# Loading the input in six pieces, three of them inside the first attention's steps

**Trace summary.** How to read it: one execution, slowest core, us unless ns; L and a number is a source line. 1 busy time by engine, 2 the same in 40 slices (tenths; PEclk the granted TensorE clock), 3 DMA queues, 4 the chain that set the end, 5 groups by cost and what they waited for, 6 DMA issues and landing times.

```text
span 891.4 us, 20538 instructions
## 1 busy us (share of the span) xinstructions
PE 752.0 (84%) x6134; PEld 539.7 (61%) x6160; DVE 610.3 (68%) x2239; ACT 467.2 (52%) x1116; POOL 440.5 (49%) x573
## 2 busy tenths in 40 slices
PE   3589999998899899966999999999998898999910
PEld 1346666655588788853555555555554687888910
DVE  3446666766467566658788888988886475656657
ACT  3357666665443233332777777777767433333324
POOL 3002454544466566644355556655323465665643
PEclk9999999999799999986999999999999899999965
DMA  7644555552477888754443445344321578787664
GB/s 206 140 98 108 128 138 126 130 130 67 132 204 215 255 248 258 230 166 114 135 124 100 134 137 137 102 138 122 113 75 36 174 212 245 230 252 242 201 177 121
DMA packets 109421, 140.37 MB, mean 157 GB/s; under 512 B 14688, under 2 KB 88544, under 8 KB 106752
## 3 DMA queue, kind: packets, MB, share of 16 engines
q1 hardware_dynamic: 100688, 121.26, 50.2%
q0 software_dynamic: 8640, 17.97, 6.0%
HBM read 101.96 MB, written 35.75 MB: 154 GB/s over the span
## 4 chain that ended last, share of the span: by engine, by line
PE 29%; DVE 11%; issue 4%; ACT 3%; DMA 3%; POOL 2%; SPq 1%; POOLq 0%; DVEq 0%; ACTq 0%
PE attn L1705 6%; PE attn L840 5%; DVE mx L1133 4%; PE max L806 4%; PE score L782 3%; PE score L1695 3%; PE max L1695 3%; PE misc L876 2%; ACT prob L512 1%; PE misc L906 1%; DMA xt<-xs 1%; PE misc L848 1%; POOL rstd L423 1%; DMA ys<-yt,idw 1%; DVE stats L408 1%
## 5 line engine op out<-in xcount | busy, mean ns | idle before, releaser
L1133 DVE TENSOR_REDUCE mx<-max 128x2 f32<-128x512 f32 x352 | 236.3, 682 | 77.3 <-PE max L806 74.3
L512 ACT ACTIVATE prob<-score 128x512 f32<-128x512 f32 x352 | 206.2, 602 | 106.7 <-PE score L782 102.7
L1461 POOL DMA_INDIRECT xs<-row,index x128 | 128.9, 1007 | 140.9 <-ACT prob L512 123.0
L1791 POOL DMA_INDIRECT ys<-yt,idw x142 | 137.3, 967 | 94.1 <-DVE yt L1765 63.1
L806 PE MATMUL max<-kst,qst 72*128 72x256 bf16 (+2 forms) x768 | 139.9, 272 | 18.6 <-DVE mx L1133 16.7
L1705 PE MATMUL attn<-wsl,prob 128*128 128x128 f32 x1136 | 148.2, 280 | 5.7 <-DVE prob L1779 5.2
L1705 PEld LDWEIGHTS attn<-wsl,prob 128*128 128x128 f32 x1136 | 137.2, 194 | 11.9 <-DVE prob L1779 9.7
L782 PE MATMUL score<-qst,kst 74*128 74x256 bf16 (+2 forms) x768 | 135.1, 264 | 2.4 <-DMA qst<-mparts 1.4
L1728 ACT ACTIVATE prob<-score,wsl 128x256 f32<-128x256 f32 (+1 forms) x78 | 35.4, 454 | 173.3 <-PE score L1695 173.0
L840 PE MATMUL attn<-prob,vaug 128*32 128x256 f32 (+1 forms) x1536 | 116.3, 375 | 1.6 <-ACT prob L512 0.7
L806 PEld LDWEIGHTS max<-kst,qst 72*128 72x128 bf16 (+1 forms) x768 | 62.5, 101 | 76.9 <-DVE mx L1133 40.1
(11 more groups left out here) (163 smaller groups left out, 1162.6 us busy)
## 6 DMA issues: line engine op xcount, KB each, us to landing
wsl<-in_wall SPq DMA_DIRECT2D x78, 578.0 KB, 4.5
scr<-parts SPq DMA_DIRECT2D x32, 384.0 KB, 3.0
qst<-scr SPq DMA_DIRECT2D x64, 192.0 KB
kst<-scr SPq DMA_DIRECT2D x16, 576.0 KB
xt<-xs SPq DMA_DIRECT2D x64, 132.0 KB, 3.2
row<-row SPq DMA_DIRECT2D x32, 128.0 KB, 4.5
yg<-ys SPq DMA_DIRECT2D x32, 128.0 KB, 2.8
kst<-scr SPq DMA_DIRECT2D x16, 192.0 KB
```

The costliest lines, as they stand in the source:

```text
L512: nc.scalar.activation(prob[:, g % 2, k, :], pS[(g * NB + k) % 2][:, :], ACT.Exp)\
L1133: nc.vector.tensor_reduce(mx[:, sl[4], a:a + 2 * n - 1:2], pM[(g * NB + k) % 2][:, :].rearrange("p (h w) -> p h w", h=n), axis=AX.X, op=AL ...
L1461: nc.gpsimd.indirect_dma_start(out=xs, out_offset=bass.IndirectOffsetOnAxis(ap=index[:, slot, c, k:k + 1], axis=0), in_=row[:, slot, c, k, ...
L1791: nc.gpsimd.indirect_dma_start(out=ys, out_offset=bass.IndirectOffsetOnAxis(ap=idw[:, k, c, 0:1].bitcast(U32), axis=0), in_=yt[:, k, c, :] ...
```

**Old kernel.**

| what | us |
|---|---|
| median of 3 runs | 891.8 (891.73 to 899.89) |
| profiled execution, its own time | 893.18 |
| its span | 891.4 |
| TensorE matmul busy | 752.0 (84%) |
| VectorE busy | 610.3 (68%) |
| ScalarE busy | 467.2 (52%) |
| GpSimd busy | 440.5 (49%) |

**Computes.**

```python
x = x + attn_a(layernorm(x), w_qkv, w_out, head_scales)   # 8 heads of 16, causal, with a geometric term
x = x + ffn(layernorm(x), Wr, br, W1, b1, W2, b2, gamma, beta)
x = x + attn_b(layernorm(x), Wq, Wk, Wv)                  # 16 heads of 8, not causal
x = x + ffn(layernorm(x), Wr, br, W1, b1, W2, b2, gamma, beta)

# ffn(t): logits = t @ Wr.T + br; top 2, softmax of the two; h = relu(t @ W1[e].T + b1[e])
#         o = h @ W2[e].T + b2[e]; layernorm(t + sum of weight * o) * gamma + beta
```

**Patch.** x comes in six pieces, of 1, 2, 3, 2, 3 and 5 batches. The first three are issued at the start. The other three are issued in the first attention's steps, each behind the write of a batch's parts: pieces 3, 4 and 5 behind batches 0, 1 and 2, the six loads of small weights behind batch 3, and the padding rows in thirds (2, 2 and 3 of 7 tiles) behind batches 4, 5 and 6. The waits count accordingly.

```diff
-FIRST = 3
+PIECES = (0, 1, 3, 6, 8, 11, B)
+LATER = 3
+SPARE_PIECES = 3
...
+        def load_x(piece):
+            lo, hi = PIECES[piece:piece + 2]
+            nc.sync.dma_start(x[:, lo * QC:hi * QC, :],
+                              x_in[lo:hi].rearrange("b (c p) d -> p (b c) d", p=P)).then_inc(s_("x_in"), 16)
+
+        def load_weights():
+            nc.sync.dma_start(wo[:, :], w_o).then_inc(s_("weights_in"), 16)
...
+        def load_spares(lo, hi):
+            nc.sync.dma_start(xs[E * REGION + lo * TILE:E * REGION + hi * TILE, :],
+                              pads[(E + lo) * TILE:(E + hi) * TILE, :]).then_inc(s_("spare_in"), 16)
...
                     nc.sync.dma_start(scr[i2].rearrange("a s p t -> p (a s) t"),
                                  parts[:, i2, :, :, :].rearrange("p a s t -> p (a s) t"))\
                         .then_inc(s_(f"scr_w{i2}"), 16)
+                if not li and isinstance(s, int):
+                    later = b[PROJECT]
+                    if 0 <= later < len(PIECES) - 1 - LATER:
+                        load_x(LATER + later)
+                    if later == len(PIECES) - 1 - LATER:
+                        load_weights()
+                    for i in range(SPARE_PIECES):
+                        if later == len(PIECES) - LATER + i:
+                            load_spares(SPARE * i // SPARE_PIECES, SPARE * (i + 1) // SPARE_PIECES)
...
-                            part = 1 + (b[1] > 0) + (b[1] >= FIRST) if isinstance(s, int) else 3
+                            part = sum(b[1] >= lo for lo in PIECES[:-1]) if isinstance(s, int) else len(PIECES) - 1
                             dve.wait_ge("x_in", 16 * part)
...
-                    sp.wait_ge("spare_in", 16)
+                    sp.wait_ge("spare_in", 16 * SPARE_PIECES)
...
-            load_x(0, 1)
+            load_x(0)
             (the constants)
-            for lo, hi in ((1, FIRST), (FIRST, B)):
-                load_x(lo, hi)
-                if lo == 1:
-                    (the projections' weights wqkv)
-            (wo, wrs, brs, gam, bet, ids; then xs<-pads in one transfer)
+            load_x(1)
+            (the projections' weights wqkv)
+            load_x(2)
```

More of the change, by code:

```diff
@@ L661, in query_rows @@
             return scr[slot][0][0:n].rearrange("s (r h) t -> r s (h t)", h=L["H"])
+        def load_x(piece):
[4 more added lines that the diff above has]
+            nc.sync.dma_start(wo[:, :], w_o).then_inc(s_("weights_in"), 16)
+            nc.sync.dma_start(wrs[:, :], wr).then_inc(s_("weights_in"), 16)
+            nc.sync.dma_start(brs[:, :, :], br.unsqueeze(1).to_broadcast([P, QC, E])).then_inc(s_("weights_in"), 16)
+            nc.sync.dma_start(gam[:, :, :], gamma.unsqueeze(1).to_broadcast([P, QC, P])).then_inc(s_("weights_in"), 16)
+            nc.sync.dma_start(bet[:, :, :], beta.unsqueeze(1).to_broadcast([P, QC, P])).then_inc(s_("weights_in"), 16)
+            nc.sync.dma_start(ids[:, :, :], id_in.rearrange("p (n k) -> p n k", k=2)).then_inc(s_("weights_in"), 16)
+        def load_spares(lo, hi):
+            nc.sync.dma_start(xs[E * REGION + lo * TILE:E * REGION + hi * TILE, :],
+                              pads[(E + lo) * TILE:(E + hi) * TILE, :]).then_inc(s_("spare_in"), 16)
         def sp_attention(sp, li, tiles_done, tiles=None):
@@ L1832, in _ @@
             sp = Waiting(sp, s_)
-            def load_x(lo, hi):
-                nc.sync.dma_start(x[:, lo * QC:hi * QC, :],
-                                  x_in[lo:hi].rearrange("b (c p) d -> p (b c) d", p=P)).then_inc(s_("x_in"), 16)
-            load_x(0, 1)
+            load_x(0)
             nc.sync.dma_start(cst[:, :, :], consts.rearrange("s p c -> p s c")).then_inc(s_("consts_in"), 16)
@@ L1841, in _ @@
             nc.sync.dma_start(cnt[:, :], counts).then_inc(s_("consts_in"), 16)
-            for lo, hi in ((1, FIRST), (FIRST, B)):
-                load_x(lo, hi)
-                if lo == 1:
[L1845 to L1856, removed]
+            load_x(1)
+            nc.sync.dma_start(wqkv[0][:, 1:3, :], w_a.rearrange("p (a c) -> p a c", a=2)).then_inc(s_("proj_in"), 16)
+            nc.sync.dma_start(wqkv[1][:, :, :], w_b.rearrange("p (a c) -> p a c", a=3)).then_inc(s_("proj_in"), 16)
+            load_x(2)
             more = None
```

**Predicted.** In the first 60 us TensorE was taken to wait for data through SyncE's one queue. 3.1 us gained less 1.2 and 0.4 us lost gave 1.5 us, so 891.8 becomes about 890.3 us, between 886.8 and 894.2.

**Outcome.** The kernel now needs 0.7% more time.

The changed kernel takes 900.37 us against 894.31 us before, medians of 42 runs each. The ratio is 1.007, with a 95% interval of 1.005 to 1.009: slower by 0.7%, or 6.06 us, where 890.3 us (886.8 to 894.2), 1.5 us faster, was predicted. Its profiled execution took 899.55 us, with a span of 897.7 us and a mean granted clock of 0.949.

A forecast was written before the change was run, and what follows sets the result against it.

The forecast's parts named there:

- the price of the late loads: First attention's steps: moved loads return between one batch's parts and the next's row maxima and stacks; 1.2 and 0.4 us lost.
- 3.1 us are gained at the start: First write of parts, freed of loads ahead, lands at about 19.1 us; 3.1 of TensorE's 6.27 us stack wait go.
- The last piece of x costs some 2.5 us past the present wait, of which 1.2 us are lost: 640 KB ahead of the first scores' 4 KB transfers costs up to 4.0 us; a 1.80 us stack wait absorbs part.
- The weights take six more issues where SyncE has slack: Weights moved into the first attention's steps: six more SyncE issues in slack; with the padding, 0.4 us lost in all.
- Each third of the padding is mostly hidden: Padding rows in thirds of 308 KB, about 1.9 us each, mostly hidden; with the weights, 0.4 us lost in all.
- The strongest way to a slower time that was named: Late pieces hold up row maxima in each of six steps, about 1 us each, against 3.1 us gained: 894.7 us.

**Why the prediction was wrong.**

The main cause, shown: the late loads stand on SyncE's queue just ahead of two 4 KB transfers of row maxima, for which TensorE's next scores wait. With the change TensorE waits 3.50, 2.77 and 2.26 us for the row maxima of batches 0, 1 and 2; before, no such wait in these steps is longer than 0.74 us. With the same loads issued behind the stack loads (which read the next batch's parts back), in the queue's pause, these waits are at most 0.65 us, and the kernel takes 1.0015 times its time before (0.997 to 1.0061) instead of 1.007 times (1.005 to 1.009). With only the weights and the padding put back to the start it takes 1.001 times (0.9976 to 1.0044).

The step that failed is the price of the late loads. The prediction put it at 1.6 us (1.2 us for x, 0.4 us for weights and padding) against 3.1 us gained at the start. By the time the parts of batch 8 are written (a batch's parts are its split queries and keys; this is the ninth such write of the first attention, used here as a mark), the traces show 8.1 us lost after a gain of 3.2 us, against the trace on which the prediction rested, and 9.7 us lost after a gain of 0.4 us between second traces of both kernels, taken on one chip.

- **"3.1 us are gained at the start": true of the trace it was read from, not of every execution.** In that trace the first write of parts queued 6.0 us behind x, weights and padding, and the first maxima started at 29.26 us; with the change they start at 25.99 us. A second trace of the unchanged kernel has them at 26.25 us already: there the queue had drained in time and the write came back in 3.3 us. How often each of the two happens, and whether the chip has a part in it, is open, for two traces were taken, of one execution each. The run with only x late and the one with the late loads behind the stack loads wrote the parts of batch 8 about 3 us sooner than that first trace (103.75 and 104.41 against 107.18 us) and still were no faster than the unchanged kernel, which speaks for the second trace as the usual one but doesn't show it. By the times the changed kernel lost 6.06 us, between the 4.9 us and the 9.3 us that it lost by the parts of batch 8 against the one trace and the other.
- **"The last piece of x costs some 2.5 us past the present wait, of which 1.2 us are lost": the wait about right, the loss too small.** The wait for the first row maxima was 0.64 us in both traces of before and 3.50 us with the change, 2.9 us more. Between the parts of batches 2 and 3 the change lost 4.4 us against the trace on which the prediction rested (3.2 us ahead, then 1.2 us behind) and 3.0 us against the second; the 1.80 us wait for stacks that was to absorb part of it isn't there in the second. With x alone left late, part came back later: the parts of batch 8 were written 1.5 us after those of the second trace of before (103.75 against 102.29 us). The 4 KB that were issued from 34.80 us were there only at 40.07 us, behind 384 KB of parts and 640 KB of x. The Trainium skill, in "DMA: Bandwidth & Descriptors", "Queues, rings and completion order", says that each DMA engine takes the descriptors of a ring in their order; by that rule a small transfer begins behind a large one that was issued before it on the same queue, and this row agrees.
- **"The weights take six more issues where SyncE has slack": wrong.** SyncE had no slack there. The six issues took from 47.72 to 51.11 us, and the row maxima of batch 1 were issued 3.85 us behind the write of parts; in the two traces of before it was 2.39 and 0.65 us. Once issued, they were used 2.5 us later, as before, so here it was the issuing that cost. TensorE waited 2.77 us, and the step lost 4.2 us against the second trace of before. The slack came later in the step: issued behind the stack loads, from 53.13 to 56.04 us, the weights were done before the next write of parts at 56.54 us.
- **"Each third of the padding is mostly hidden": wrong for the first, right for the other two.** Behind the first third (264 KB; the thirds are 264, 264 and 396 KB, not 308 KB each) TensorE waited 2.26 us and the step lost 2.8 us against the second trace of before; behind the second and the third nothing more was lost. Weights and padding together had been put at 0.4 us; putting them back to the start moved the parts of batch 8 from 112.10 to 103.75 us, 8.35 us.
- **Left out altogether: the clock behind a stall.** A wait was counted as its own length. But behind each of the three stalls TensorE's granted clock was at or near half for about 4 us, with the engine busy. With idle matmuls in the stalls the clock stayed at 1.00 in those stretches, and the parts of batch 5 were written 4.0 us sooner (71.64 against 75.61 us). The unchanged kernel has one such stretch itself (0.57 from 47 to 51 us in its first trace, 0.62 from 38 to 42 us in its second), so two of the three are new. An estimate of the rest, from the second trace of before: 2.9, 2.8 and 1.6 us more of waiting for row maxima, less the 1.0 us that it waits for stacks, are 6.3 us; with the 4.0 us that is about the 9.9 us lost by the parts of batch 5.
- **The strongest way to a slower time that was named had the right mechanism**, row maxima held up by late pieces, but spread it over six steps of about 1 us, for 894.7 us. It was three steps, of 2.9, 4.2 and 2.8 us between the first trace with the change and the second before, and a start that in one of two traces had nothing to give.

Issuing the row maxima ahead of the late loads didn't mend it: their waits fell to 0.66 us and less, but then the stack loads stood behind the 640 KB, TensorE waited 4.17 us for them, and the kernel took 1.008 times its time before (1.0044 to 1.0116).

**What to carry to other kernels.**

On one queue a load that nobody waits for yet isn't free: ask what is issued next behind it and who waits for that, count SyncE's time for each issue as well as the bytes, and put such loads where the queue then stands idle. Here even the best place only brought the time of before back. A gain that rests on when a burst of loads happens to have drained should be read from two traces. A stall can cost more than its length: keeping TensorE busy through three of them brought 4.0 us back here, but two further waits, of 1.89 and 1.27 us, then took more than that.

**What the runs showed of the hardware.**

- The same program's opening loads took different times in its two traces (perhaps on two chips): the 13 batches of x landed 11.0 us after their issue in one trace and 9.1 us in the other, and the issue behind them held SyncE for 6.93 us in one and 4.46 us in the other. The first maxima started 3.0 us apart, at 29.26 and 26.25 us.
- Two 4 KB transfers of row maxima were used 2.5 us after their issue when no large load was issued just ahead of them (38.44 to 40.91 us before, 51.15 to 53.65 us behind the weights), 5.3 us behind 384 KB of parts and 640 KB of x, and 5.2 us behind 264 KB of padding copied from DRAM to DRAM.
- The length of a wait alone didn't tell what the clock did behind it. Behind a wait of 0.64 us, with TensorE busy 2.52 of the 4 us up to 37 us, the second trace of before had 4 us at 0.62; behind one of 0.66 us, in the run with the row maxima issued first, the clock stayed at 1.00. A wait of 1.89 us, with TensorE busy 4.34 of the 4.5 us just ahead of it, was followed by 7 us at 0.53, longer than the stretches of about 4 us behind the waits of 2.26 to 3.50 us; one of 1.27 us in the same run was followed by 4 us at 1.00.
